# Adding the mixing products and the final sum of blocks 0 to 13 by accumulating DMA

## What was changed

The four adds of each of the blocks 0 to 13 are accumulating DMAs from `prod` to `mix`, issued by GpSimd one after another, each after the one before has landed. Their final sum is made in two steps: ScalarE scales the input block in place, and another accumulating DMA adds it to `mix`. Blocks 14 and 15 stay as they are. The planner counts 3.5 us (`ADD`) for such a transfer, and plans no VectorE time for it.

```diff
+            BEAT, SHORT, ADD = 4.4, 2.95, 3.5
+            MOVED = 4 * 14
+            def added(eng, k):
+                if k < MOVED:
+                    eng.wait_ge(mix_moved, 16 * (k + 1))
+                else:
+                    eng.wait_ge(mix_added, k - MOVED + 1)
...
+                        if b in shared and shared.index(b) * 4 < MOVED:
+                            last[b] = len([w for w in last if w in moved])
+                            moved.append(b)
+                            due["x1 scaled", b] = scalar_slot(due["mix norm", b] + 0.1)
+                            due["final add", b] = due["x1 scaled", b] + 1.0
+                            due["store", b] = due["final add", b] + ADD
+                        else:
+                            wide.append([due["mix norm", b] + 0.9, final(b)])
...
+                    def move_products(b):
+                        i = shared.index(b)
+                        while turn[b] >= MX and due.get(("store", at_turn[turn[b] - MX]), 1e9) + 2.4 > now[0]:
+                            yield None
+                        while i > 0 and i * 4 - 1 not in adds:
+                            yield None
+                        due["share", b] = scalar_slot(max(now[0] + 0.3, free[0]))
+                        free[0] = due["share", b] + 1.3
+                        for n in range(4):
+                            k = i * 4 + n
+                            t = due["share", b] if n == 0 else due["product", b, n - 1]
+                            due["product", b, n] = scalar_slot(max(t + 1.3, adds.get(k - 2, 0) + 0.3, free[0]))
+                            free[0] = due["product", b, n] + 1.3
+                            due["add", b, n] = max(due["product", b, n] + 1.7, adds.get(k - 1, 0) + 0.1)
+                            adds[k] = due["add", b, n] + ADD
+                            while due["add", b, n] > now[0]:
+                                yield None
+                        while adds[k] > now[0]:
+                            yield None
+                        added(dve, k)
+                        yield from mix_stats(b)
...
+                    def add_product(b, n):
+                        k = shared.index(b) * 4 + n
+                        if n == 0:
+                            pool.wait_ge(ini_ready, k // 4 + 1)
+                        pool.wait_ge(prod_ready, k + 1)
+                        if k > 0:
+                            added(pool, k - 1)
+                        pool.dma_start(mix[:, turn[b] % MX, :], prod[:, k % 2, :], accum_op=ALU.add)\
+                            .then_inc(mix_moved, 16)
+                    def final_add(b):
+                        pool.wait_ge(fin_n, mixed[b] + 1)
+                        pool.wait_ge(xs_scaled, last[b] + 1)
+                        if last[b] > 0:
+                            pool.wait_ge(fin_moved, 16 * last[b])
+                        pool.dma_start(mix[:, turn[b] % MX, :], xs[:, b % XS, :], accum_op=ALU.add)\
+                            .then_inc(fin_moved, 16)
...
                     def product(b, n):
...
                         if k >= 2:
-                            act.wait_ge(mix_added, k - 1)
+                            added(act, k - 2)
...
+                    def x1_scaled(b):
+                        act.wait_ge(lnx, b // CA * 8 + 7)
+                        added(act, shared.index(b) * 4 + 3)
+                        a.activation(xs[:, b % XS, :], xs[:, b % XS, :], ACT.Copy, scale=xri[:, b:b + 1])\
+                            .then_inc(xs_scaled, 1)
```

More of the change, by code:

```diff
@@ L1382, in mamba_mlp_mhc @@
             mix_added = sem("mixing_products_added")
+            mix_moved = sem("mixing_products_added_by_dma")
             mx_step = sem("mixing_steps")
@@ L1388, in mamba_mlp_mhc @@
             fin = sem("block_output_ready")
+            xs_scaled = sem("x1_scaled")
+            fin_moved = sem("block_output_ready_by_dma")
             b_out = [sem(f"output_slot{t}_stored") for t in range(MX)]
-            BEAT, SHORT = 4.4, 2.95
+            BEAT, SHORT, ADD = 4.4, 2.95, 3.5
             def begins(w):
@@ L1408, in mamba_mlp_mhc @@
             last = {}
+            moved = []
             adds = {}
@@ L1602, in begin_mixing @@
                                 shared.append(b)
-                                wide.append([now[0] + 0.3, add_products(b)])
+                                moved = shared.index(b) * 4 < MOVED
+                                wide.append([now[0] + 0.3, (move_products if moved else add_products)(b)])
                     def sinkhorn(u):
@@ L1708, in mix_stats @@
                         due["mix norm", b] = scalar_slot(now[0] + 1.6)
-                        wide.append([due["mix norm", b] + 0.9, final(b)])
+                        if b in shared and shared.index(b) * 4 < MOVED:
[6 more added lines that the diff above has]
+                            wide.append([due["mix norm", b] + 0.9, final(b)])
                         yield 0.2
@@ L1759, in add_products @@
                             if n > 0:
-                                dve.wait_ge(mix_added, k)
+                                added(dve, k - 1)
                             v.tensor_tensor(mix[:, turn[b] % MX, :], mix[:, turn[b] % MX, :], prod[:, k % 2, :], ALU.add)\
@@ L1766, in add_products @@
                             yield 0.65
-                        dve.wait_ge(mix_added, i * 4 + 4)
+                        added(dve, i * 4 + 3)
                         yield from mix_stats(b)
@@ L1772, in final @@
                         dve.wait_ge(fin_n, mixed[b] + 1)
-                        last[b] = len(last)
+                        last[b] = len([w for w in last if w not in moved])
                         v.scalar_tensor_tensor(mix[:, turn[b] % MX, :], xs[:, b % XS, :], xri[:, b:b + 1],
@@ L1876, in store @@
                     def store(b):
-                        sp.wait_ge(fin, last[b] + 1)
+                        if b in moved:
+                            sp.wait_ge(fin_moved, 16 * (last[b] + 1))
+                        else:
+                            sp.wait_ge(fin, last[b] + 1)
                         sp.dma_start(out_b[b], mix[:, turn[b] % MX, :]).then_inc(b_out[turn[b] % MX], 16)
@@ L1954, in mix_scale @@
                         g.tensor_tensor(fs[:, one], xc[:, one], fs[:, one], ALU.subtract).then_inc(lnf, 1)
-                    for _, (kind, *n) in planned(("out scale", "x1 scales", "mix scale"), -1, 1e9):
+                    def add_product(b, n):
[14 more added lines that the diff above has]
+                            .then_inc(fin_moved, 16)
+                    for _, (kind, *n) in planned(("out scale", "x1 scales", "mix scale", "add", "final add"), -1, 1e9):
+                        if kind == "final add":
+                            final_add(*n)
+                        if kind == "add":
+                            add_product(*n)
                         if kind == "out scale":
@@ L2049, in mix_norm @@
                                      bias=fs[:, b:b + 1], scale=fr[:, b:b + 1]).then_inc(fin_n, 1)
+                    def x1_scaled(b):
[3 more added lines that the diff above has]
+                            .then_inc(xs_scaled, 1)
                     def streams_work(t0, t1):
                         for _, step in planned(("transpose copy", "exps", "x pre copy", "branch copy", "share",
-                                                "product", "mix norm"), t0, t1):
+                                                "product", "mix norm", "x1 scaled"), t0, t1):
+                            if step[0] == "x1 scaled":
+                                x1_scaled(step[1])
                             if step[0] == "transpose copy":
```

## The program it belongs to

```python
H_res = sinkhorn_log(H_res_logits)              # 4x4 per token, 50 rounds
H_pre, H_post = softmax(H_pre_logits), softmax(H_post_logits)
H_res = (1 - g) * I + g * H_res
y = einsum('btnc,btn->btc', x_streams, H_pre) @ W_branch
x_mixed = einsum('btij,btjc->btic', H_res, x_streams)
y_distributed = einsum('btc,btn->btnc', y, H_post)
...
x = x + layernorm(x_mixed + y_distributed)
```

## Baseline

| what | value |
|---|---|
| median time | 982.3 us |
| profiled execution, time / span | 981.21 / 979.5 us |
| PE (TensorE) busy | 792.7 us (81%) |
| DVE (VectorE) busy | 805.1 us (82%) |
| ACT (ScalarE) busy | 430.8 us (44%) |
| POOL (GpSimd) busy | 134.7 us (14%) |
| DMA | 74.57 MB, 23.2% of 16 engines' span |
| chain that ended last | PE 28%, DVE 23%, ACT 6% |

### One profiled run, no edit

The page is one execution under the profiler, slowest core; times in us unless marked ns, Lnnn a source line. Parts: engine busy times, 40 slices in busy tenths (PEclk is TensorE's granted clock), DMA queues, the critical chain, the costliest instruction groups (busy, mean ns, idle before and its releaser), DMA issues.

```text
span 979.5 us, 18051 instructions
## 1 busy us (share of the span) xinstructions
PE 792.7 (81%) x5408; PEld 708.2 (72%) x5408; DVE 805.1 (82%) x3851; ACT 430.8 (44%) x1116; POOL 134.7 (14%) x283
## 2 busy tenths in 40 slices
PE   4799999999997888999999999999999999530000
PEld 4678788788775877999998899898899998420000
DVE  6888888798786365479898898898898988989986
ACT  6445555555565443231325413624514624425232
POOL 2123213212121000100002001101110110201010
PEclk9899999999999999999999999999999999855555
DMA  8001011011024344522223322242232232000000
GB/s 336 31 23 65 9 58 64 21 43 43 22 80 178 110 137 146 183 62 80 78 64 97 97 66 98 65 120 75 65 132 55 64 118 57 33 1 22 1 22 22
DMA packets 34149, 74.57 MB, mean 76 GB/s; under 512 B 4112, under 2 KB 6800, under 8 KB 33552
## 3 DMA queue, kind: packets, MB, share of 16 engines
q1 hardware_dynamic: 34064, 73.58, 23.2%
HBM read 57.31 MB, written 16.25 MB: 75 GB/s over the span
## 4 chain that ended last, share of the span: by engine, by line
PE 28%; DVE 23%; ACT 6%; issue 4%; DMA 3%; POOL 1%; SPq 0%; DVEq 0%; ACTq 0%; POOLq 0%
PE bank L170 17%; PE bank L2124 8%; DVE colv L1647 3%; DVE colv L1650 3%; DVE pm L1653 2%; DVE pm L1643 2%; DVE rowv L1640 2%; ACT prod L2042 2%; DVE rowv L1637 2%; DMA down_lo_scr<-dn_lo 2%; PE bank L2143 2%; DVE th L1463 1%; DVE g_lo L1471 1%; DVE mix L1761 1%; PE bank L2133 1%
## 5 line engine op out<-in xcount | busy, mean ns | idle before, releaser
L170 PE MATMUL bank<-h_hi,up_hi 128*128 128x256 f32 x448 | 128.5, 287 | 3.9 <-DVE up_lo L1431 3.9
L170 PE MATMUL bank<-h_hi,gate_hi 128*128 128x256 f32 x448 | 127.9, 285 | 0.7 <-PEq L308 0.7
L170 PE MATMUL bank<-h_lo,up_hi 128*128 128x256 f32 x448 | 126.6, 283 | 0.0
L170 PE MATMUL bank<-h_hi,up_lo 128*128 128x256 f32 x448 | 126.6, 283 | 0.0
L170 PE MATMUL bank<-h_hi,gate_lo 128*128 128x256 f32 x448 | 125.7, 281 | 0.0
L170 PE MATMUL bank<-h_lo,gate_hi 128*128 128x256 f32 x448 | 125.1, 279 | 0.0
L1995 ACT CAST g_hi<-th 128x256 fp32r<-128x256 f32 x100 | 40.5, 405 | 142.1 <-DVE th L1463 139.6
L1077 PE MATMUL bank<-u_hi,win_hi 128*128 128x256 f32 x320 | 98.6, 308 | 4.4 <-ACT dt_h L526 3.0
L1988 ACT ACTIVATE th<-bank 128x256 f32<-128x256 f32 x100 | 38.4, 384 | 135.8 <-PE bank L170 135.6
L2124 PE MATMUL bank<-dn_hi,g_hi 128*128 128x512 f32 x224 | 90.6, 404 | 2.5 <-DVE g_lo L1471 2.5
L1077 PE MATMUL bank<-u_hi,win_lo 128*128 128x256 f32 x320 | 91.3, 285 | 0.0
(11 more groups left out here) (221 smaller groups left out, 2116.2 us busy)
## 6 DMA issues: line engine op xcount, KB each, us to landing
dn_lo<-down_lo_scr SPq DMA_DIRECT2D x98, 256.0 KB, 2.6
x_t<-in_x SPq DMA_DIRECT2D x8, 512.0 KB, 4.2
h_scr<-h SPq DMA_DIRECT2D x8, 512.0 KB, 2.6
h2t_scr<-h2t SPq DMA_DIRECT2D x8, 512.0 KB, 2.9
h_first<-h2t_scr SPq DMA_DIRECT2D x8, 512.0 KB, 3.6
hm<-h_scr SPq DMA_DIRECT2D x8, 512.0 KB, 4.0
xs<-in_x SPq DMA_DIRECT2D x8, 512.0 KB, 4.6
out<-mix SPq DMA_DIRECT2D x16, 256.0 KB, 2.7
```

What stands on the lines that cost most here:

```text
L170: ins = t_.matmul(out, wv[:, j, k * P:k * P + P], hv[:, m % 2, k, :], start=(n == 0), stop=(n == 3 * KD - 1))
```

## Measured

The edit hardly moved the run time (+0.45%).

The changed kernel takes 986.29 us (median of five, 982.96 to 986.91) against 982.09 us: a ratio of 1.0045, 95% interval 1.0026 to 1.0063. It is slower, by about 4 us. The forecast was 975 us.

What follows compares the result with a forecast made beforehand. The prediction took TensorE to bound the kernel until about 840 us and VectorE after 860 us. From 982.3 us it took 2 for relief and 9 for the tail and added 4 for stalls: 975 us, range 964 to 991.

Steps and rivals of the forecast that it cites:

- the charge of 4 us for new stalls in the main phase: Before the tail: ScalarE's products waiting for transfers, and GpSimd's scale steps between the adds, were to add 4 us.
- 2 us of relief: Before 840 us: taking adds off VectorE was to give back perhaps 2 us, because TensorE holds the end there.
- the strongest way to the other side: Adds landing in 4.5 us or more stall engines 2 us per tile; block 13 stores late: about 992 us (slower: 0.35).
- The tail's 9 us: After 860 us, VectorE setting the pace: some 9 us of the 13.9 us taken off it should reach the end.
- 13.9 us of adds and sums of blocks 10 to 13: In the tail: 16 adds of 0.680 us and 4 final sums of 0.752 us leave busy VectorE.
- just fit: In the tail: eight adds of blocks 12 and 13, about 30 us instead of 10, still fit beside the last chain.

## Afterwards

### Why the prediction was wrong, and what of it held

**The main cause.** The kernel became about 4 us slower because the stage beside the MLP, from its first to its last output on VectorE, grew by 12.3 us (391.3 to 403.6), more than the tail behind it shrank (9.3 us). It grew because each engine works through an order fixed with 3.5 us per transfer, 3.6 with the margin, while the transfers came 4.15 to 4.95 us apart there (16.6 to 19.8 us for the four adds of one block). VectorE stood at block statistics for 13.8 us in seven waits between 500 and 845 us, with the MLP's next step behind it in its list, and TensorE stood in turn: its idle time in the stage grew from 14.2 to 25.0 us. With the planner's 3.5 replaced by 4.5 us and every transfer kept, the stage took 389.4 us, the waits 1.3 us, and the kernel 969.06 us against 981.37 us before. With the order of 3.5 us kept and the transfers replaced by memsets, the stage took 388.1 us. So neither the order nor the transfers alone lengthened this stage, but the order made for shorter ones.

**The step that failed** was the charge of 4 us for new stalls in the main phase, set against 2 us of relief: +2 was forecast there and +12.3 measured. The mechanism was right and had been named, and named again as the strongest way to the other side, with a condition of 4.5 us per landing and 2 us of stall per tile. The stalls set in with a median landing of 3.4 us. The single landing time was the wrong measure: some adds landed in 4.5 us or more (4.7 and 4.5 us ahead of the longest of those waits, 5.1 to 5.2 us close behind the previous block's final sum), others stood in GpSimd's queue behind its scale steps or waited for ScalarE's product. What counted was the spacing that came of all this, 4.15 to 4.95 us, where adds with nothing between them came 3.77 us apart. The plan alone could have been a warning: its 3.6 us per add left no margin, and an engine with a fixed order can only stand when an add is late.

**The tail's 9 us agree in size only, which is luck.** The prediction took them as part of the 13.9 us of adds and sums of blocks 10 to 13 off a busy VectorE. The tail shrank by 9.3 us because the last Sinkhorn chain ended 102.4 us behind the last MLP output instead of 111.6. But that output came 12.3 us later: counted from the first MLP output, the chain ended at 506.0 us, where it had been 502.9. It came no sooner; the chains had more time beside a longer stage.

Blocks 10 to 13 moved alone, with the stage of 391.3 us unchanged, did bring the last chain 9 us sooner (494.0 us), and yet the kernel gained nothing: 982.15 us against 981.37. From the end of the chain of blocks 12 and 13 to block 13's statistics, their eight serial transfers took 38 us, where the same adds on VectorE took 15.8, and block 15, waiting for one of the two `mix` slots, became the end. The prediction's step that they "just fit" beside the last chain, with about 30 us instead of 10, was the second wrong one. Blocks 0 to 9 moved alone shortened the tail by 5.1 us, but behind a stage of 403.6 us; their last chain ended at 509.9 us. The relief of VectorE shows only without the stalls: with 4.5 us in the plan the last chain ended at 484.3 us, 18.6 us sooner than before. There, too, block 15 and not the chain sets the end: the kernel ends 27.8 us behind its last chain, and only 20.5 us behind it without transfers. That is the difference of their tails, 122.7 and 115.9 us.

**What stays open.** Four executions of the changed kernel took 986 to 987 us and the profiled one 982.96 us; where these lost 3 us more is not in a trace, and the traced one is only 1.7 us slower than the traced kernel before (12.3 - 9.3 - 1.3 in the part ahead). The part ahead of the MLP stage varied from 454.2 to 457.6 us over the profiled executions, in code that the change does not touch.

### What to carry to other kernels

In a kernel whose order is fixed ahead, the planned duration of an asynchronous step is part of the code: 3.5 us, where the steps came 4.15 to 4.95 us apart, turned a gain of 12 us (with 4.5 us) into a loss of 4. Take it from the spacing of the steps in the issuing queue, with what else stands in that queue, not from the median landing time; of the two values tried, the longer was better by 17 us. A stage that gets shorter behind one that got longer has not gained by itself: count its chains from a point ahead of both.

### What the runs showed of the hardware

An accumulating DMA of 256 KB from SBUF to SBUF, issued by GpSimd, landed in 3.4 us in the median, 3.2 to 5.8 over all, and held GpSimd for 0.905 us (mean) at issue; one after another they came 3.77 us apart at best. Issued about half a microsecond behind another such transfer, three of them beside the MLP landed in 5.1 to 5.2 us. The Trainium skill, page "DMA: Bandwidth & Descriptors", section "Anatomy of one DMA — SWDGE (gpsimd) path", fits 2.0 us plus the bytes over 436e3 for a DMA on this path, which gives an estimate of 2.6 us; the trace shows 0.8 us more for the accumulating kind, and the measurement decides.

The transfers added 92.92 - 74.57 = 18.35 MB to the DMA traffic, and the loads of the down projection's weights (256 KB each) landed in 2.7 us instead of 2.6 in the median. With 4.5 us in the plan the same 18.35 MB were moved, these loads landed in 2.7 us too, and the kernel took 969.06 us: the added traffic by itself was not what cost the time.
